# Plain fp32 head projections from unsplit weights, and value streams convolved on TensorE

## The chip, the cores and the metric

The kernel runs on the 8 NeuronCores of one Trainium2 chip. The metric is the device time of the slowest core in microseconds. Each core computes one half of the 512 tokens of one of four sequences and does not talk to the others. A core has TensorE (matmuls, its results go to PSUM, eight banks of 128 x 512 fp32), VectorE, ScalarE, GpSimd and SyncE, which issues most DMA transfers.

## The reference, cut to what matters

Two layers, each a gated delta-rule attention with a feed-forward beside it. Of the attention, with 16 key heads and 32 value heads of 128:

```python
mixed = x @ W_qkv                      # x is layer-normed, 256 wide
z = x @ W_z
xp = jnp.pad(mixed, ((0, 0), (KW - 1, 0), (0, 0)))
conv = sum((xp[:, i:i + Tt, :] * conv_w[:, i] for i in range(KW)))   # KW = 4
q, k, v = jnp.split(jax.nn.silu(conv), [KEY_DIM, 2 * KEY_DIM], axis=-1)
...
def step(S, inp):                      # over the tokens, per head
    qt, kt, vt, gt, bt = inp
    S = S * jnp.exp(gt)[..., None, None]
    pred = jnp.einsum('bhk,bhkv->bhv', kt, S)
    u = (vt - pred) * bt[..., None]
    S = S + jnp.einsum('bhk,bhv->bhkv', kt, u)
    return (S, jnp.einsum('bhk,bhkv->bhv', qt, S))
```

The output is normalized, gated with `silu(z)` and multiplied by `W_out`. The first layer's feed-forward is a mixture of six experts, the second's has its weights looked up from a table of 16 values by index.

## The kernel before

All is fp32, channels on partitions and 512 tokens along the free axis for projections. A key head belongs to two value heads, so "a head" `a` has five streams beside the key: q (0), two values (1, 2), two gates z (3, 4), made in the order `ORDER = (3, 0, 4, 1, 2)`. Four heads make a group, four groups a layer; a group is processed in four chunks of 128 tokens. The second layer gives out only the last two chunks, so its q and z streams are 260 and 256 columns wide.

Each layer has a `prologue` and `delta_attention`. The **prologue** normalizes x, projects and convolves the 16 keys (`project`, `convolve_keys`, `products`: a loop over heads with two PSUM banks in turn), solves small triangular blocks on GpSimd, computes the feed-forward (`experts` at lines 666 and 680; in the first layer also `Decode`, which looks up the second layer's weight table in slices of 480 columns: `top_bit` and `merge` on VectorE, `make_pairs` on ScalarE), and then makes the streams of heads 0 to 3. **`delta_attention`** has 16 iterations, one for each group and chunk (`it`, with `G, c = divmod(it, 4)`); in each of the first twelve it also makes the five streams of head `it + 4`, called the fill.

`HeadProjections` holds this work. The weights and the transposed x are split in a high part of type `float32r` and a low rest: `split_high` (line 231, ScalarE copies 512 and 768 columns) and `split_low` (238, VectorE subtracts). `project` (260) then makes, for each half `k` of the 256 channels, three matmuls:

```python
pairs = ((high, self.m.x_high), (high, self.m.x_low), (low, self.m.x_high))
for n in terms:
    wt, xt = pairs[n]
    ins = self.nc.tensor.matmul(self.bank(a, t)[:, 0:HALO + SEQ - at], wt[:, k, t, :], xt[:, k, at:],
                                start=(k == 0 and n == 0), stop=(k == KD - 1 and n == 2))
```

`begin_conv` (269, ScalarE) scales the bank by the last tap into the output tile, `convolve` (286, VectorE) adds the other three taps from the bank, `silu_conv` (292) and `silu_z` (299) finish. The keys do the same at lines 643, 751, 1016 and 756, from weights split at 743 and 874. The prologue's heads use five banks and two sets of weights, `delta_attention` two banks.

The order on every engine is written out by hand in `body` of each engine's block. On TensorE an iteration is: blocks (1474), fill of stream 0, `Xd` (1488), key turn (1426), fill of 4, `W` turns (1500, 1506), query turn (1435), fill of 1, corner (1519), fill of 2, state products (1530, 1536), key products (1441), y (1548), state and output (1556, 1561), stream 3 of the next head, turns of the output (1580), output weights (1589), value turn (1455). ScalarE copies y (1727) after `silu_conv(1)` and, in a group's first iteration, after the scaling of `wo` (1722); it squares queries for 1441 at 1611. VectorE computes `vn` (1859) between 1530 and 1548, the diagonals `diag_b` (1780), the decay (1790), the gate (1829) and the residual (1897).

Of the kernel before, what the change touches and what calls it, by code (L numbers as in the profile page):

```python
# [7 lines left out]
F32R = mybir.dt.float32r  # L8
# [53 lines left out]
BLOCKS_OUT = (0, 2)  # L62
LN_EPS, NORM_EPS, RMS_EPS = 1e-5, 1e-6, 1e-6
# [25 lines left out]
class Decode:  # L89


    def __init__(self, nc, sb, sem, pairs, idx, bits, top):
        self.nc, self.pairs, self.idx, self.bits, self.top = nc, pairs, idx, bits, top
        self.lut, self.step = sb("lut", [P, LUT]), sb("lut_step", [P, PAIRS])
        self.lut_in, self.idx_in, self.stored = sem("lut_in"), [sem("idx_in_0"), sem("idx_in_1")], [sem("slice_out_0"), sem("slice_out_1")]
        self.step_ok, self.bits_ok, self.top_ok, self.pairs_ok, self.merged = (sem(x) for x in (
            "lut_step_ok", "bits_ok", "top_bit_ok", "pairs_ok", "merged"))
# [9 lines left out]
    def load(self, sp, d, s):  # L107
        if s >= 2:
            sp.wait_ge(self.bits_ok, 3 * (s - 1))
            sp.wait_ge(self.top_ok, s - 1)  # L110
        sp.dma_start(self.idx[:, s % 2, 0:self.width(s)], d["idx"][:, self.columns(s)]).then_inc(self.idx_in[s % 2], 16)
# [6 lines left out]
    def top_bit(self, dve, s):  # L118

        n = self.width(s)  # L120
        dve.wait_ge(self.idx_in[s % 2], 16 * (s // 2 + 1))
        if s >= 2:
            dve.wait_ge(self.pairs_ok, PAIRS * (s - 1))
        self.nc.vector.tensor_scalar(self.top[s % 2][:, 0:n], self.idx[:, s % 2, 0:n], PAIRS - 0.5, None,
# [14 lines left out]
    def merge(self, dve, s):  # L139
# [4 lines left out]
        for level in range(3):  # L144
            self.nc.vector.tensor_scalar(self.bits[:, level, 0:n], self.idx[:, s % 2, 0:n], 1 << level, None,
# [12 lines left out]
class AttentionTiles:  # L158
# [3 lines left out]
    def __init__(self, sb, m, L):  # L162
        self.w_raw = sb("w_raw", [P, KD, PROJS, P])
        self.w_high = sb("w_high", [P, KD, PROJS, P], F32R)
        self.w_low = sb("w_low", [P, KD, PROJS, P], F32R)
        self.taps = sb("taps", [P, KHEADS, CONVS, TAPS])
        self.q_all = sb("q_all", [P, 2, LANE, SEQ])
# [4 lines left out]
class HeadProjections:  # L172
# [3 lines left out]
    def __init__(self, nc, m, L, d, tiles, sem, pj, first, odd=None):  # L176
        self.nc, self.m, self.L, self.d, self.first, self.pj = nc, m, L, d, first, pj
        self.banks = pj.shape[1]
        self.out_at = P * out_from(L)
        self.taps = tiles.taps  # L180
        even = [tiles.w_raw[:, :, :, :], tiles.w_high[:, :, :, :], tiles.w_low[:, :, :, :]]
        self.w_raw, self.w_high, self.w_low = zip(even, odd) if odd else zip(even)
        self.held = len(self.w_raw)
        self.q_all, self.v_all, self.z_out = tiles.q_all, tiles.v_all, tiles.z_out

        self.split_before = 1 if first else 0
        self.w_in, self.w_high_ok, self.w_low_ok = [sem("w_in_even"), sem("w_in_odd")], sem("w_high_ok"), sem("w_low_ok")
# [8 lines left out]
    def bank(self, a, t):  # L196
        return self.pj[:, self.made(a, t) % self.banks, :]

    def conv_of(self, a, t):

        G, b = divmod(a, LANE)
        return self.q_all[:, G % 2, b, :] if t == 0 else self.v_all[:, G % 2, t - 1, b, :]

# [7 lines left out]

    def load_weights(self, sp, a):
        done = a - self.first - self.split_before
        if done >= self.held:
            sp.wait_ge(self.w_low_ok, 2 * (done - self.held + 1))
        sp.dma_start(self.w_raw[a % self.held], self.d[f"wx{self.L}"][a]).then_inc(self.w_in[done % 2], 16)
# [7 lines left out]
    def split_high(self, act, a, lo, hi):  # L224

        done = a - self.first - self.split_before
        act.wait_ge(self.w_in[done % 2], 16 * (done // 2 + 1))

        if a - self.first >= self.held:
            act.wait_ge(self.proj_mm, PROJS * (a - self.first - self.held) + (PROJS if lo == 0 else LAST_Z))  # L230
        self.nc.scalar.activation(self.w_high[a % self.held][:, :, lo:hi, :], self.w_raw[a % self.held][:, :, lo:hi, :],
                                  ACT.Copy).then_inc(self.w_high_ok, 1)

    def split_low(self, dve, a, lo, hi):
        done = a - self.first - self.split_before
        dve.wait_ge(self.w_high_ok, 2 * done + (2 if lo == 0 else 1))
        at = a % self.held
        self.nc.vector.tensor_tensor(self.w_low[at][:, :, lo:hi, :], self.w_raw[at][:, :, lo:hi, :],
                                     self.w_high[at][:, :, lo:hi, :].bitcast(F32), ALU.subtract).then_inc(self.w_low_ok, 1)

    def project(self, pe, a, t, k, terms=(0, 1, 2)):

        if k == 0 and terms[0] == 0:
            split = a - self.first - self.split_before
            if split >= 0:
                pe.wait_ge(self.w_low_ok, 2 * split + (2 if t < CONVS else 1))

            if self.made(a, t) >= self.banks:
                r, n = divmod(self.made(a, t) - self.banks, PROJS)
                before = ORDER[n]  # L250
                if before < CONVS:
                    pe.wait_ge(self.conved, CONVS * r + before + 1)
# [3 lines left out]
        high, low = self.w_high[a % self.held], self.w_low[a % self.held]  # L256
        pairs = ((high, self.m.x_high), (high, self.m.x_low), (low, self.m.x_high))
# [1857 lines left out]
```

## Time and profile before

| | |
|---|---|
| median of 3 runs | 1250.88 us (1242.9 to 1252.5) |
| the profiled execution | 1249.84 us, its span on the slowest core 1248.0 us |
| spans of the 8 cores | 1228.9 to 1248.0 us |
| mean granted TensorE clock | 0.882 to 0.900 of full |
| first prologue | 0 to about 238 us |
| first `delta_attention` | iterations 0 to 11: 238 to 589 us; 12 to 15: to 684 |
| second prologue | 684 to about 860 us |
| second `delta_attention` | iterations 0 to 11: 860 to 1160 us; 12 to 15: to 1243 |

The time of a kernel is its slowest core's. Busy time is the union of an engine's instructions; a matmul's record ends later than its successor begins, so TensorE's busy time holds these tails too. PEld is the loading of weights, which lies beside the matmuls. A plain fp32 matmul is two records.

### The profile page before, as it was taken

Reading aid. Unit: us, or ns where it says so; the run is one execution under the profiler, and the core shown is the slowest. Engines: PE = TensorE matmul, PEld = TensorE weight load, DVE = VectorE, ACT = ScalarE, POOL = GpSimd, SP = SyncE. Lnnn points to the kernel's source line nnn. Section 1 sums busy time; section 2 is a strip of 40 time slices with the busy share of each in tenths; the row PEclk is TensorE's granted clock in tenths of the full one; section 3 lists DMA queues with packets and bytes.
Section 4 is the critical chain, followed back from the end, with each engine's and each line's share of the span. In section 5 each row is a group of like instructions: output and inputs, shape, how many; then the busy total and the mean of one; then the engine's idle time right before and its main releaser. Section 6 shows DMA issues by size and latency. Waiting matters only on the chain. (4 is left out here: it accounts for less than half of the span.)

```text
span 1248.0 us, 21987 instructions; the slowest of 8 cores (1228.9 to 1248.0 us)
## 1 busy us (share of the span) xinstructions
PE 977.7 (78%) x7236; PEld 823.0 (66%) x7236; DVE 957.8 (77%) x1917; ACT 751.1 (60%) x2199; POOL 464.6 (37%) x625
## 2 busy tenths in 40 slices
PE   4759745689889989998886657845789789788786
PEld 3545534477778877787786546634677677677675
DVE  8795976589888988887764868566888788789574
ACT  3647864476676668676653454344767666865742
POOL 1173000565166507650221009207533842951020
PEclk9979877699999999998988687886899899989888
DMA  6764331743663355353430376426355344544530
GB/s 176 194 165 117 106 131 55 186 132 117 165 159 112 117 166 154 124 184 93 127 95 5 142 207 167 129 90 179 100 185 179 101 140 157 166 118 127 143 98 9
DMA packets 197280, 165.93 MB, mean 133 GB/s; under 512 B 101584, under 2 KB 168016, under 8 KB 195792
## 3 DMA queue, kind: packets, MB, share of 16 engines
q1 hardware_dynamic: 180272, 156.14, 43.6%
q10 hardware_dynamic: 16896, 8.39, 2.3%
q8 instruction: 59, 0.97, 0.3%
q14 instruction: 53, 0.43, 0.1%
HBM read 119.54 MB, written 44.92 MB: 132 GB/s over the span
## 5 line engine op out<-in xcount | busy, mean ns | idle before, releaser
L1951 POOL TENSOR_TENSOR fac_l<-den_l,powers 128x4 f32<-128x4 f32 x48 | 47.8, 1008 | 245.5 <-DVE den_l L1887 245.4
L1146 POOL TENSOR_TENSOR late_t_l<-late_t_l,late_step_l 128x30 f32<-128x30 f32 (+9 forms) x180 | 114.2, 635 | 14.1
L1144 POOL TENSOR_TENSOR late_step_l<-late_k,late_t_l 128x30 f32<-128x30 f32 (+9 forms) x180 | 108.0, 600 | 13.0
L286 DVE SCALAR_TENSOR_TENSOR v_all_l<-pj_l,taps_l,v_all_l 128x511 f32<-128x511 f32 x144 | 107.0, 743 | 7.4 <-ACT v_all_l L269 4.0
L1943 POOL TENSOR_TENSOR qd_l<-q_all_l,row_runs_l 128x512 f32<-128x512 f32 x40 | 53.2, 1352 | 148.3 <-PE kk_l L1441 137.3
L260 PE MATMUL pj_l<-x_high,w_high_l 128*128 128x512 f32 (+2 forms) x240 | 101.2, 421 | 7.9 <-DVE q_all_l L286 4.0
L1548 PE MATMUL gb_l<-vn_l,X_l 128*128 128x128 f32 x512 | 75.3, 306 | 22.0 <-DVE vn_l L1859 14.6
L1589 PE MATMUL gb_l<-wo_l,gT_l 128*128 128x256 f32 x384 | 89.6, 384 | 2.8 <-ACT Z_l L1743 2.7
L260 PE MATMUL pj_l<-x_high,w_low_l 128*128 128x512 f32 (+2 forms) x240 | 90.1, 375 | 1.3 <-DVE W_l L1841 1.0
L260 PE MATMUL pj_l<-x_low,w_high_l 128*128 128x512 f32 (+2 forms) x240 | 90.2, 376 | 0.0
L1897 DVE SCALAR_TENSOR_TENSOR x<-gb_l,fac_l,x 128x256 f32<-128x256 f32 x192 | 77.4, 476 | 14.5 <-POOL fac_l L1951 14.0
L1790 DVE TENSOR_TENSOR_SCAN decay_l<-row_gains_l,diag_b_l 128x512 f32<-128x512 f32 x64 | 82.1, 1323 | 7.5 <-DMA row_gains_l<-rows_dram 7.5
L1727 ACT ACTIVATE y_l<-gb_l 128x512 f32<-128x512 f32 x64 | 37.7, 597 | 83.1 <-PE gb_l L1548 82.9
L1548 PEld LDWEIGHTS gb_l<-vn_l,X_l 128*128 128x128 f32 x512 | 69.4, 215 | 27.1 <-DVE vn_l L1859 17.8
L1930 POOL TENSOR_SCALAR late_t_l<-late_k 128x1024 f32<-128x1024 f32 x6 | 22.3, 3718 | 163.5 <-POOLq L86 163.5
L1841 DVE TENSOR_SCALAR W_l<-gb_l 32x128 f32<-32x128 f32 x128 | 36.7, 287 | 60.1 <-PE gb_l L1488 57.1
L1016 DVE SCALAR_TENSOR_TENSOR keys_l<-bk_l,key_taps_l,keys_l 128x511 f32<-128x511 f32 (+2 forms) x96 | 71.2, 747 | 11.8 <-ACT keys_l L751 9.4
L1589 PEld LDWEIGHTS gb_l<-wo_l,gT_l 128*128 128x128 f32 x384 | 70.1, 190 | 15.3 <-ACT Z_l L1743 6.5
L1637 ACT ACTIVATE vn_l<-kk_l,ncol_l 128x128 f32<-128x128 f32 x256 | 69.8, 399 | 0.0
L1556 PE MATMUL gb_l<-y_l,ke_l 128*128 128x128 f32 x384 | 58.5, 307 | 12.1 <-ACT y_l L1727 12.0
L292 ACT ACTIVATE v_all_l<-v_all_l 128x512 f32<-128x512 f32 x64 | 40.2, 628 | 45.7 <-DVE v_all_l L286 45.6
L1859 DVE SCALAR_TENSOR_TENSOR vn_l<-gb_l,run,vn_l 128x128 f32<-128x128 f32 x192 | 52.2, 342 | 19.9 <-PE gb_l L1530 19.8
(233 smaller groups left out, 2858.8 us busy)
## 6 DMA issues: line engine op xcount, KB each, us to landing
w_raw_l<-in_wx SPq DMA_DIRECT2D x28, 640.0 KB, 4.7
row_gains_l<-rows_dram SPq DMA_DIRECT2D x32, 512.0 KB, 6.3
row_runs_l<-rows_dram SPq DMA_DIRECT2D x32, 512.0 KB, 7.7
zT_l<-z_dram SPq DMA_DIRECT2D x24, 512.0 KB, 5.2
k_dram<-keys_l ACTq DMA_DIRECT2D x32, 256.0 KB, 3.3
kk_dram<-key_kkS_l SPq DMA_DIRECT2D x32, 256.0 KB, 3.1
z_dram<-z_out_l SPq DMA_DIRECT2D x32, 256.0 KB, 2.8
kT_l<-k_dram SPq DMA_DIRECT2D x32, 256.0 KB, 3.4
```

The costliest lines, as they stand in the source:

```text
L260: ins = self.nc.tensor.matmul(self.bank(a, t)[:, 0:HALO + SEQ - at], wt[:, k, t, :], xt[:, k, at:], start=(k == 0 and n == 0), stop=(k == ...
L286: self.nc.vector.scalar_tensor_tensor(out, src, self.taps[:, a, t, i:i + 1], out, ALU.mult, ALU.add).then_inc(self.tap if i else self.conv ...
L1016: nc.vector.scalar_tensor_tensor(out, pk[:, h % 2, 0:SEQ - back], taps[:, h, i:i + 1], out, ALU.mult, ALU.add).then_inc(key_tap if i else ...
L1144: ops.tensor_tensor(prod, bcast(K[:, j, j + 1:], 2, j), bcast(t[:, j, 0:j], 1, below), ALU.mult).then_inc(solve, 1)
L1146: ops.tensor_tensor(t[:, j + 1:, 0:j], t[:, j + 1:, 0:j], prod, ALU.subtract).then_inc(solve, 1)
L1548: ins = nc.tensor.matmul(gb[:, 0, g, bank(b)], X[:, g, bank(b)], vn[:, g, bank(b)], start=True, stop=True)
L1556: ins = nc.tensor.matmul(gb[:, 0, g, bank(b)], ke[:, g, bank(b)], y[:, g, bank(b)], start=True, stop=True)
L1589: ins = nc.tensor.matmul(gb[:, b // 2, g, (b % 2) * DIM:(b % 2 + 1) * DIM], gT[:, g, bank(b)], wo[:, b, g, :], start=True, stop=True)
L1637: ins = nc.scalar.activation(vn[:, g, bank(b)], kk[:, g, bank(b)], ACT.Copy, scale=ncol[:, b:b + 1])
L1790: nc.vector.tensor_tensor_scan(decay[:, g, :], gains[:, g, :], diag_b[:, g, :], 0.0, ALU.mult, ALU.add).then_inc(decay_ok, 1)
L1897: nc.vector.scalar_tensor_tensor(xt, gb[:, b // 2, g, (b % 2) * DIM:(b % 2 + 1) * DIM], fac[:, g, b:b + 1], xt, ALU.mult, ALU.add).then_in ...
L1943: nc.gpsimd.tensor_tensor(qd[:, g, :, :], queries(it + 1), by4(runs[:, (it + 1) % 2, g, :]), ALU.mult).then_inc(qd_ok[g], 1)
```

## The change

Weights and x are no longer split: `project` makes one plain fp32 matmul for each half of the channels, and the key weights are all loaded at once. The value streams are convolved on TensorE (both in `delta_attention`, stream 2 alone in the prologue): ScalarE copies the bank to `raw`, VectorE spreads the four taps to diagonal matrices, four plain matmuls with shifted reads of `raw` add up in the same bank, and `silu_conv` reads the bank. The heads of the prologue get all eight banks as these come free, and `silu_conv` of a head's value streams stands in the next head's turn. The index slices have four buffers in place of two, the head weights a ring of three.

```diff
-    def split_high(self, act, a, lo, hi):
...
-    def split_low(self, dve, a, lo, hi):
...
-        for n in terms:
-            wt, xt = pairs[n]
-            ins = self.nc.tensor.matmul(self.bank(a, t)[:, 0:HALO + SEQ - at], wt[:, k, t, :], xt[:, k, at:],
-                                        start=(k == 0 and n == 0), stop=(k == KD - 1 and n == 2))
+        ins = self.nc.tensor.matmul(self.bank(a, t)[:, 0:HALO + SEQ - at], self.w[:, a % WEIGHT_RING, k, t, :],
+                                    self.m.xT[:, k, at:], start=(k == 0), stop=(k == KD - 1))
...
+        if t in self.on_pe:
+            n = self.nth(a, t)
+            if n >= TAP_RING:
+                act.wait_ge(self.tap_mm, n - TAP_RING + 1)
+            self.nc.scalar.activation(self.raw[:, n % TAP_RING, HALO:], self.bank(a, t), ACT.Copy).then_inc(self.raw_ok, 1)
...
+    def spread_taps(self, dve, a, t):
+        n = self.nth(a, t)
+        if n >= TAP_RING:
+            dve.wait_ge(self.tap_mm, n - TAP_RING + 1)
+        self.nc.vector.tensor_tensor(self.tap_diag[:, n % TAP_RING, :, :], bcast(self.m.eye[:, :], 1, TAPS),
+                                     bcast(self.taps[:, a, t, :], 2, P), ALU.mult).then_inc(self.diag_ok, 1)
+
+    def convolve_on_pe(self, pe, a, t):
+        n = self.nth(a, t)
+        pe.wait_ge(self.diag_ok, n + 1)
+        pe.wait_ge(self.raw_ok, n + 1)
+        for i in range(TAPS):
+            ins = self.nc.tensor.matmul(self.bank(a, t), self.tap_diag[:, n % TAP_RING, i, :],
+                                        self.raw[:, n % TAP_RING, i:i + SEQ], start=(i == 0), stop=(i == TAPS - 1))
+        ins.then_inc(self.tap_mm, 1)
...
@@ prologue @@
+        free_from = (0, 1, 4, 7) + ((2, 3, 5, 6) if L == 0 else (5, 2, 3, 6))
+        heads = HeadProjections(nc, m, L, d, tiles, sem, [bk[:, i, :] for i in free_from], first=0, held=0, on_pe=(2,))
...
                 for a in range(LANE):
-                    for n, t in enumerate(ORDER):
+                    for t in ORDER:
...
                         for k in range(KD):
                             heads.project(pe, a, t, k)
+                        if a > 0 and t == ORDER[1]:
+                            heads.convolve_on_pe(pe, a - 1, 2)
+                heads.convolve_on_pe(pe, LANE - 1, 2)
...
@@ delta_attention, TensorE @@
                     if not last and gives(it + 1):
                         key_products(it + 1)
+                    if a < KHEADS and c > 0:
+                        heads.convolve_on_pe(pe, a, 1)
 
                     for g in range(GROUPS):
...
                         ins.then_inc(y_mm[g], 1)
+                    if a < KHEADS and c == 0:
+                        heads.convolve_on_pe(pe, a, 1)
...
                             ins.then_inc(o_mm[g], 1)
+                    if a < KHEADS:
+                        heads.convolve_on_pe(pe, a, 2)
                     if a + 1 < KHEADS:
                         for k in range(KD):
                             heads.project(pe, a + 1, ORDER[0], k)
```

## Rows read from the trace of the kernel before

**Rows 1.** page, part 1: busy us, share of span, number of instructions

```profile
PE 977.7 (78%) x7236; PEld 823.0 (66%) x7236; DVE 957.8 (77%) x1917; ACT 751.1 (60%) x2199; POOL 464.6 (37%) x625
```

**Rows 2.** stages: us, busy PE PEld DVE ACT POOL, granted clock, DMA, GB/s

```profile
238.20:588.90 350.70, 321.83 (x2610) 271.92 (x2610) 295.80 (x616) 244.33 (x821) 171.22 (x223) 0.96 0.47 138
588.90:684.00 95.10, 79.36 (x712) 72.13 (x712) 58.99 (x150) 51.98 (x208) 19.16 (x17) 0.87 0.29 89
859.80:1160.40 300.60, 252.48 (x2250) 219.41 (x2250) 249.86 (x526) 203.02 (x652) 150.23 (x208) 0.94 0.48 143
1160.40:1243.00 82.60, 64.25 (x604) 58.70 (x604) 47.99 (x122) 42.48 (x160) 12.45 (x11) 0.86 0.32 90
```

**Rows 3.** waits of TensorE, 238:589 and 860:1160: total, times, longest

```profile
PE kk_l L1441 <- ACT kk_l L1611: 7.3, 3, 2.4
PE kk_l L1435 <- ACT q_all_l L292: 6.8, 3, 2.3
PE gb_l L1556 <- ACT y_l L1727: 3.7, 2, 2.2
...
PE gb_l L1548 <- DVE vn_l L1859: 11.2, 8, 3.1
PE gb_l L1556 <- ACT y_l L1727: 8.4, 3, 3.4
PE gb_l L1580 <- DVE gT_l L1829: 6.8, 9, 1.4
```

**Rows 4.** TensorE in order of time: start, us; float32r, 512 and 256 columns

```profile
297.14 0.39 PE L260 MATMUL pj_l<-x_high,w_high_l 128*128 128x512 f32 x1
297.37 0.40 PE L260 MATMUL pj_l<-x_low,w_high_l 128*128 128x512 f32 x1
...
885.62 0.28 PE L260 MATMUL pj_l<-x_low,w_high_l 128*128 128x256 f32 x1
885.74 0.28 PE L260 MATMUL pj_l<-x_high,w_low_l 128*128 128x256 f32 x1
```

**Rows 5.** TensorE in order of time: trains of plain fp32 matmuls

```profile
108.68 3.60 PE L666 MATMUL bk_l<-xnT_l,w_l 128*88 128x512 f32 x8
...
929.23 3.62 PE L1589 MATMUL gb_l<-wo_l,gT_l 128*128 128x256 f32 x16
```

**Rows 6.** groups by line and shape: count, busy us, mean ns, idle before

```profile
L286 DVE SCALAR_TENSOR_TENSOR v_all_l<-pj_l,taps_l,v_all_l 128x511 f32<-128x511 f32 x48 | 35.2, 733 | 4.0 <-ACT v_all_l L269 4.0
L1780 DVE TENSOR_TENSOR diag_b_l<-eye,bcol_l 128x512 f32<-128x512 f32 x64 | 45.2, 748 | 1.1
L238 DVE TENSOR_TENSOR w_low_l<-w_raw_l,w_high_l 128x768 fp32r<-128x768 f32 x28 | 27.6, 985 | 0.0
L238 DVE TENSOR_TENSOR w_low_l<-w_raw_l,w_high_l 128x512 fp32r<-128x512 f32 x28 | 22.3, 797 | 8.1 <-ACT w_high_l L231 8.1
...
L231 ACT ACTIVATE w_high_l<-w_raw_l 128x768 fp32r<-128x768 f32 x28 | 23.3, 831 | 0.0
L231 ACT ACTIVATE w_high_l<-w_raw_l 128x512 fp32r<-128x512 f32 x28 | 17.4, 622 | 6.7 <-DMA w_raw_l<-in_wx 6.7
```

**Rows 7.** ScalarE in order of time, in an iteration that opens a group

```profile
369.66 1.99 ACT L1722 ACTIVATE wo_l<-wo_l,normw_l 128x2048 f32<-128x2048 f32 x1
```

**Rows 8.** prologues: waits of VectorE and TensorE, then instructions by time

```profile
DVE lane_tt_l L124 <- DMA v_all_l<-in_idx: 10.6, 1, 10.6
...
PE bk_l L260 <- DVE wk_low_l L238: 17.7, 3, 11.9
...
147.77 0.99 PE L260 MATMUL bk_l<-x_high,w_high_l 128*128 128x512 f32 x1
...
216.20 0.63 ACT L292 ACTIVATE v_all_l<-v_all_l 128x512 f32<-128x512 f32 x1 [1.45 <-DVE v_all_l L286]
...
794.54 0.38 PE L260 MATMUL bk_l<-x_high,w_high_l 128*128 128x256 f32 x1
...
840.21 0.63 ACT L292 ACTIVATE v_all_l<-v_all_l 128x512 f32<-128x512 f32 x1 [1.59 <-DVE v_all_l L286]
```

More of the change, by code:

```diff
@@ L7 @@
 F32 = mybir.dt.float32
-F32R = mybir.dt.float32r
 I32 = mybir.dt.int32
@@ L62 @@
 BLOCKS_OUT = (0, 2)
+WEIGHT_RING = 3
+HELD = 2
+TAP_RING = 2
+IDX_RING = 4
 LN_EPS, NORM_EPS, RMS_EPS = 1e-5, 1e-6, 1e-6
@@ L202, in conv_of, with nth, on_dve @@
         return self.q_all[:, G % 2, b, :] if t == 0 else self.v_all[:, G % 2, t - 1, b, :]
+    def nth(self, a, t):
+        return len(self.on_pe) * (a - self.first) + self.on_pe.index(t)
+    def on_dve(self, a, t):
+        rest = [u for u in range(CONVS) if u not in self.on_pe]
+        return len(rest) * (a - self.first) + rest.index(t)
     def start(self, t):
@@ L210, in lead, with loads @@
         return HALO + 1 if t == 0 and self.out_at else 0
+    def loads(self, a):
+        return (a - self.first - self.held) // WEIGHT_RING + 1
     def load_weights(self, sp, a):
[L213 to L216, printed above, removed]
+        done = a - self.first - WEIGHT_RING
+        if done >= 0:
+            sp.wait_ge(self.proj_mm, PROJS * (done + 1))
+        sp.dma_start(self.w[:, a % WEIGHT_RING, :, :, :], self.d[f"wx{self.L}"][a]).then_inc(self.w_in[a % WEIGHT_RING], 16)
     def store_gates(self, sp, a, g):
@@ L222, in store_gates, with project @@
                      self.z_out[:, g, self.out_at:].rearrange("p (c n) -> p c n", n=P)).then_inc(self.z_stored[g], 16)
-    def split_high(self, act, a, lo, hi):
[L226 to L232, printed above, removed]
-    def split_low(self, dve, a, lo, hi):
[L235 to L249, printed above, removed]
+    def project(self, pe, a, t, k):
+        if k == 0:
+            if t == ORDER[0] and a - self.first >= self.held:
+                pe.wait_ge(self.w_in[a % WEIGHT_RING], 16 * self.loads(a))
+            if self.made(a, t) >= len(self.banks):
+                r, n = divmod(self.made(a, t) - len(self.banks), PROJS)
                 before = ORDER[n]
-                if before < CONVS:
-                    pe.wait_ge(self.conved, CONVS * r + before + 1)
+                if before in self.on_pe:
+                    pe.wait_ge(self.v_silu, GROUPS * r + before)
+                elif before < CONVS:
+                    pe.wait_ge(self.conved, self.on_dve(self.first + r, before) + 1)
                 else:
@@ L576, in _ @@
                     sp.wait_ge(heads.z_stored[g], 16 * LANE)
+                for a in range(LANE, LANE + HELD):
+                    sp.wait_ge(heads.w_in[a % WEIGHT_RING], 16 * heads.loads(a))
                 if L == 0:
@@ L602, in turn_x @@
                             ins.then_inc(rest_turned, 1)
-                    pe.wait_ge(copied, KD)
+                    for k in range(KD):
+                        pe.wait_ge(copied[k], 1)
                     pe.wait_ge(consts, 64)
@@ L1109, in _ @@
                 for a in range(LANE):
-                    heads.convolve(dve, a, 0)
-                    if a == 0:
-                        dve.wait_ge(k_mm, KHEADS)
-                    heads.split_low(dve, a + 1, CONVS, PROJS)
-                    for t in range(1, CONVS):
+                    for t in range(CONVS):
                         heads.convolve(dve, a, t)
-                    heads.split_low(dve, a + 1, 0, CONVS)
             @block.gpsimd
@@ L1195, in delta_attention @@
         fac = sb("fac", [P, GROUPS, LANE])
-        heads = HeadProjections(nc, m, L, d, tiles, sem, ps("pj", [P, 2, SEQ]), first=LANE)
+        pj = ps("pj", [P, 2, SEQ])
+        heads = HeadProjections(nc, m, L, d, tiles, sem, [pj[:, i, :] for i in range(2)], first=LANE, held=HELD,
+                                on_pe=(1, 2))
         kk = ps("kk", [P, 2, WIDE])
@@ L1460, in body, with fill @@
                     a = it + LANE
-                    def fill(n, k=range(KD), terms=(0, 1, 2)):
+                    def fill(n, k=range(KD)):
                         if a < KHEADS:
                             for kd in k:
-                                heads.project(pe, a, ORDER[n], kd, terms)
+                                heads.project(pe, a, ORDER[n], kd)
                     if outs(it) > 0:
```

234 lines of the change are left out of this document (92 added, 142 removed).

## The prediction, written before the changed kernel was run

> **What bounds the kernel now.** First the busy shares of the page: TensorE 78%, VectorE 77%, ScalarE 60% [rows 1]. No engine is full over the whole span, so the stages have to be read apart. The table by stage [rows 2] has, for each layer, the twelve iterations of `delta_attention` that project a head of a later group beside the recurrence (heads 4 to 15), and the four after them that project none. In the first layer's twelve the matmuls are busy 321.8 of 350.7 us, VectorE 295.8, ScalarE 244.3: TensorE is idle for 2.4 us of a 29.2 us iteration. In the second layer it is 252.5 of 300.6, VectorE 249.9: 4.0 idle of 25.05. The table of waits of these stretches [rows 3] tells where the idle time is: little of it is one wait in every iteration, much of it comes once in four (three times in a layer, 2 to 3 us each), in the iteration that opens a group. So anything added to TensorE's stream in these 24 iterations lengthens them, save what falls into those 29 and 48 us.
>
> **The price of a product.** Now a 512-column product is three `float32r` matmuls, and consecutive ones start 0.23 us apart: 0.69 us per 128 rows of depth; at 256 columns they start 0.12 apart, 0.36 [rows 4]. A plain fp32 matmul is two records in this trace. The experts' first layer (line 666, four products, eight records) takes 3.60 us, of which some 0.16 is the last one's tail (a record of 0.39 whose successor starts after 0.23), so 0.43 a record, 0.86 a product. Line 1589 has sixteen records of 256 columns in 3.62: 0.216 each, 0.43 a product [rows 5]. So the plain form is dearer on TensorE: +0.17 us at 512 columns, +0.07 at 256, though it has fewer instructions. The Trainium skill ("FP8 and Floating Point Precision", TensorE Precision Notes) says that true fp32 makes four passes through the array. Scaled from the three-term row, four passes for three would be 0.92, and the added 1.7 below would be 2.3. The trace agrees on the direction and is a little below in size; the row is taken.
>
> **The change, part by part, in the 24 iterations.**
> Projections, first layer: 5 streams x 2 products x 0.17 = +1.7 us an iteration. Second: two value streams, 4 x 0.17 = 0.7, and the query and gate streams of 256 or 260 columns, 6 x 0.07 = 0.4, so +1.1.
> Convolutions: two value streams x 4 taps = 8 plain fp32 products of 512 columns, 8 x 0.86 = +6.9 us of TensorE in either layer. No operation of before has a tap matrix as its weights; its records are those of line 666 in shape and type, a low end is the one-record form (8 x 0.23 = 1.8), which I exclude as the operands are fp32, the high end the half clock (twice as much).
> That is +8.6 and +8.0 us: over 12 iterations each, +103 and +96.
> VectorE loses six tap instructions of 0.74 and the two subtractions of 0.80 and 0.99, and gets two spreads of the taps, like line 1780 at 0.75: 4.4 + 1.8 - 1.5 = 4.7 us less an iteration. ScalarE loses the two copies for the high halves (0.83 and 0.62) [rows 6]. Both lie beside TensorE, so I price these savings only by the waits they remove.
> Waits: in an iteration past the group's first, convolution 1 stands between the state products and the product that waits for `vn`, convolution 2 between the output products and the transposes that wait for the gate. They cover the waits for `vn` and the gated output. In the group's first iteration convolution 1 stands behind the y product, while ScalarE's queue has its `silu_conv(1)` ahead of the y copies, and between them the scaling of `wo`, 1.99 us [rows 7]. So TensorE ends convolution 1, and then waits for 0.6 + 2.0 + 0.6 and some 0.2 of semaphores = 3.4 us, where it waits 2 to 3 now; ahead of it, 1.8 stay of the 2.4 for the squares. That is three times a layer. First layer: 3 x 5.2 + 3 x 2.0 (the query turn that waits for this iteration's own head) + 9 x 0.4 = 25 of the 28.9 stay. Second: 3 x 4.9 + about 9 = 24 of 48.1. The bounds are none left and all left.
> On SyncE's queue a head's weights are asked for two heads ahead, behind products that are then a whole iteration old, so nothing is held up behind them; the bytes stay the same.
> So the twelve iterations gain 103 - 4 = +99 and 96 - 24 = +72 us. The eight iterations without a fill stay as they are.
>
> **The clock.** The granted clock is 0.96 and 0.94 of full in the two stretches [rows 2], so 14 and 18 us could come back at the most if no half-clock stretch were left (twice the missing share in time, half of it in cost). The Trainium skill ("TensorE: Matmul & The Clock Gate", Why this matters for your kernels) says that steady work keeps the clock full and idle gaps lose it. The trace agrees so far: 0.96 with 2.4 us idle an iteration, 0.94 with 4.0, 0.87 and 0.86 in the stretches without a fill. The group-opening waits stay, so I take -8, between 0 and -32.
>
> **The prologues.** Weight splits: on VectorE two lots of key weights and head 0's, some 4.5 us a layer while it convolves keys. Against it a key's projection is 0.34 longer, at two banks in turn; I take -1 a layer (between -6 and +6).
> Index slices: VectorE waits 10.6 us for the third [rows 8]; four slices loaded ahead remove that. Late next: ScalarE's pairs of the later slices, which VectorE then merges as they come, so I count on 6 to 10 of it.
> First heads: TensorE starts them at 147.8, ScalarE ends the last `silu` at 216.8, and 17.7 us of this are waits for split weights alone [rows 8]. TensorE's work for four heads becomes 4 x (10 x 0.86 + 4 x 0.86) = 48 us. The experts ended at 147.8; I put that at 140, as the late slice held up the same stages. With eight banks TensorE goes seven projections ahead (12 us), then waits for ScalarE, which has the decode first and copies the first value stream out at about 162 (the 167 at which it would now, less 5). 36 us are left, plus a few at half clock: it ends near 202, -15, the index slices included (between 0 and -25). Second layer: from 794.5 to 840.8 now [rows 8]; 4 x 9.5 = 38 us, no decode ahead: 834, -7 (0 to -12). Together the prologues give -24.
>
> **Sum.** 99 + 72 - 8 - 24 = +139. The profiled execution took 1249.8 us (span 1248.0), 1 below the median shown, so 1389 against it, and 1390 in a run like the median. I take 1388.
>
> **Rivals.**
> *The added work falls into the gaps:* no wait is left in the 24 iterations and the clock comes back. 103 - 29 = 74, 96 - 48 = 48, clock -24, prologues -24: 1324. For it: VectorE and ScalarE are freed by 4.7 and 1.5 us. Against: the group-opening waits hang on ScalarE's order.
> *More stalls:* the head start of the eight banks gives nothing (+24), and the group-opening waits run at half clock (2 us more, six times): 1425.
> *TensorE has room that busy time hides.* Weight loads are busy 271.9 of 350.7 and 219.4 of 300.6 us [rows 2]. If they were the measure, 6.5 and 6.8 us an iteration would be free, so +2.1 and +1.2 would show: 12 x 3.3 - 24 = +16, 1266. The Trainium skill ("Perfetto Trace Analysis", Identifying the Most-Contended Engine) judges TensorE's headroom by exactly this share. Against: the starts 0.23 apart in [rows 4] leave no room inside a projection.
> *Faster:* the loop is really VectorE's (its 295.8 us have dependent steps all along), and TensorE only follows. Then each of 24 iterations loses 4.7: 1250 - 113 - 24 = 1113. It decides if TensorE's stream, 35.4 us, were shorter than VectorE's chain, now at most 29.2: it would need half-price matmuls.
> *The change does little:* convolution products overlap others: within 1%.
>
> **How the numbers follow.** Forecast 0.56; gaps filled 0.19; more stalls 0.13; room by weight loads 0.05; faster 0.04; no change 0.03. A measurement of this kernel tells about 1% (12 us) from no change. Faster 0.04, same 0.03, slower 0.93. The forecast's own range is 1350 to 1425; the range takes in the gaps-filled case: 1320 to 1430.
>
> **What would show it.** Iterations of the first layer near 37 us and of the second near 31, TensorE busy over 90% in both stretches; tap products at 0.43 a record; VectorE's share of the twelve down to 65%; y copies late only in group-opening iterations; the wait for the index slice gone; heads of the prologue ending near 202. It is wrong if plain fp32 records at 512 columns start 0.23 apart, or if TensorE's idle share in the twelve stays at 8% or more.

## The result and the profile after

The changed kernel takes 1379.7 us (median of 4 runs, 1376.9 to 1387.0) against 1250.6 before: ratio 1.105, 95% interval 1.099 to 1.112. That is 129 us slower; the forecast was 138. The profiled execution's span is 1376.1 us, against 1248.0. Where a range below reaches far above its median, one run of it was disturbed and is not in the ratio.

The page of the kernel after, part 1 (busy us, share of the span, instructions), answers to [rows 1], and below it are two of its groups (form and count, then busy us, mean ns, and idle time before them):

```profile
PE 1177.1 (86%) x7300; PEld 814.0 (59%) x7300; DVE 815.4 (59%) x1725; ACT 692.0 (50%) x2125; POOL 461.2 (34%) x625
...
L287 PE MATMUL pj_l<-raw_l,tap_diag_l 128*128 128x512 f32 x384 | 175.1, 599 | 0.0
L318 ACT ACTIVATE v_all_l<-pj_l 128x512 f32<-128x512 f32 x48 | 28.7, 597 | 243.6 <-PE pj_l L287 243.6
```

TensorE has 199 us more to do, VectorE 142 us less. VectorE's saving has shortened nothing, and ScalarE, which now ends the value streams, waits 243.6 us in front of 48 instructions for the tap products. The diagonal matrices are 127 parts in 128 zeros, but a tap product takes as long as a projection's: both have records that start 0.43 us apart.

The same kernel by stage answers to [rows 2] (us, busy time of PE, PEld, DVE, ACT, POOL with their instructions, granted clock, DMA share, GB/s): the twelve iterations with a fill of each layer, and behind each those without one.

```profile
234.40:669.00 434.60, 414.75 (x2684) 281.89 (x2684) 249.94 (x546) 228.40 (x798) 173.08 (x223) 0.98 0.37 110
669.00:761.00 92.00, 77.64 (x697) 71.40 (x698) 54.07 (x139) 50.45 (x198) 16.86 (x15) 0.85 0.31 92
937.10:1291.50 354.40, 330.83 (x2324) 231.44 (x2324) 198.96 (x456) 183.24 (x630) 146.36 (x208) 0.99 0.40 119
1291.50:1371.00 79.50, 61.29 (x606) 55.65 (x604) 47.94 (x122) 42.35 (x160) 12.78 (x11) 0.89 0.31 92
```

TensorE is busy for 95% and 93% of the two stretches with a fill. The first grew by 83.9 us (PE's busy time by 92.9), the second by 53.8 (78.4). What remains idle is 19.9 and 23.6 us, and TensorE's waits in the same stretches, to be read against [rows 3] (total us, times, longest; the two layers are divided by the dots), say where:

```profile
PE gb_l L1543 <- ACT y_l L1712: 9.2, 3, 3.1
PE kk_l L1426 <- ACT kk_l L1600: 5.4, 3, 1.8
PE kk_l L1420 <- ACT q_all_l L318: 4.7, 3, 1.6
...
PE gb_l L1543 <- ACT y_l L1712: 9.2, 3, 3.1
PE kk_l L1411 <- ACT vn_l L1626: 4.7, 11, 0.6
PE gb_l L1533 <- ACT X_l L1669: 4.3, 3, 1.4
PE gb_l L1578 <- ACT Z_l L1728: 3.0, 3, 1.0
```

In the first layer nearly every entry has a count of three: the iterations that open a group. TensorE in order of time, in an iteration that opens none (start, us, count, and in brackets an idle stretch and its releaser):

```profile
361.33 1.06 PE L1426 MATMUL kk_l<-q_all_l,kT_l 128*128 128x128 f32 x8
362.23 3.60 PE L287 MATMUL pj_l<-raw_l,tap_diag_l 128*128 128x512 f32 x8
365.66 1.95 PE L1533 MATMUL gb_l<-vn_l,X_l 128*128 128x128 f32 x16
367.45 2.01 PE L1548 MATMUL gb_l<-ap_l,y_l 128*128 128x128 f32 x16
369.29 3.60 PE L287 MATMUL pj_l<-raw_l,tap_diag_l 128*128 128x512 f32 x8
372.73 1.88 PE L255 MATMUL pj_l<-xT,w_l 128*128 128x512 f32 x4
```

A convolution's train is 3.60 us long and starts the next group 3.43 us later, eight records of 0.43: the price that [rows 5] gave for line 666. No wait stands anywhere in it; TensorE simply has this much to do.

One profiled execution is one draw, so I use the median over its eight cores for each stage below. The starts are those of the copy of `copy_z32` on ScalarE, once in each iteration; "between" is the four iterations without a fill and the second prologue together (the medians of its two parts, split at the start of the sixteenth iteration, added).

| median of 8 cores, us | first prologue | fill, layer 0 | between | fill, layer 1 | rest | runs' median |
|---|---|---|---|---|---|---|
| before | 233.8 | 347.2 | 269.5 | 300.0 | 86.4 | 1250.6 |
| after | 228.5 | 434.0 | 267.7 | 356.2 | 85.6 | 1379.7 |
| convolutions on VectorE | 210.6 | 343.8 | 253.6 | 285.7 | 85.1 | 1189.0 |
| y copies first | 229.8 | 416.5 | 266.0 | 341.6 | 84.9 | 1350.5 |
| spread first | 222.2 | 432.0 | 264.3 | 356.2 | 87.7 | 1370.1 |
| both orders | 220.8 | 417.1 | 270.0 | 343.9 | 86.6 | 1347.6 |
| VectorE, five banks | 217.2 | 345.6 | 255.9 | 284.9 | 83.8 | 1201.4 |
| VectorE, y copies first | 212.0 | 340.0 | 254.4 | 280.4 | 85.0 | 1182.2 |
| VectorE, rounded products | 211.3 | 338.4 | 253.4 | 283.5 | 84.9 | 1184.5 |

### The profile page after: what moved, and what is told of

The parts are those of the page before. It is cut to its first block and busy times, and to the rows that moved or that the text cites. A ratio compares the mean times of both kernels' runs of the same rounds, so it can differ in the third digit from the quotient of the medians.

```text
span 1376.1 us, 21747 instructions; the slowest of 8 cores (1365.9 to 1376.1 us)
## 1 busy us (share of the span) xinstructions
PE 1177.1 (86%) x7300; PEld 814.0 (59%) x7300; DVE 815.4 (59%) x1725; ACT 692.0 (50%) x2125; POOL 461.2 (34%) x625
## 5 line engine op out<-in xcount | busy, mean ns | idle before, releaser
L255 PE MATMUL pj_l<-xT,w_l 128*128 128x512 f32 (+2 forms) x480 | 205.9, 551 | 2.2 <-DVE q_all_l L307 2.2
L287 PE MATMUL pj_l<-raw_l,tap_diag_l 128*128 128x512 f32 x384 | 175.1, 599 | 0.0
L318 ACT ACTIVATE v_all_l<-pj_l 128x512 f32<-128x512 f32 x48 | 28.7, 597 | 243.6 <-PE pj_l L287 243.6
L1924 POOL TENSOR_TENSOR qd_l<-q_all_l,row_runs_l 128x512 f32<-128x512 f32 x40 | 62.4, 1579 | 184.8 <-PE kk_l L1426 184.8
L255 PEld LDWEIGHTS pj_l<-xT,w_l 128*128 128x128 f32 x480 | 84.8, 193 | 61.2 <-issue 52.2
L287 PEld LDWEIGHTS pj_l<-raw_l,tap_diag_l 128*128 128x128 f32 x384 | 70.3, 193 | 70.5 <-issue 70.5
L1127 POOL TENSOR_TENSOR late_step_l<-late_k,late_t_l 128x30 f32<-128x30 f32 (+9 forms) x180 | 99.5, 553 | 13.0
L655 PE MATMUL bk_l<-xT,wk_l 128*128 128x512 f32 x128 | 70.8, 683 | 23.4 <-DVE keys_l L1011 23.3
L1578 PEld LDWEIGHTS gb_l<-wo_l,gT_l 128*128 128x128 f32 x384 | 69.6, 190 | 17.7 <-ACT Z_l L1728 10.0
L1533 PE MATMUL gb_l<-vn_l,X_l 128*128 128x128 f32 x512 | 67.3, 288 | 5.3 <-ACT X_l L1669 5.3
L1543 PE MATMUL gb_l<-y_l,ke_l 128*128 128x128 f32 x384 | 56.0, 297 | 18.4 <-ACT y_l L1712 18.4
L1805 DVE SCALAR_TENSOR_TENSOR S_l<-S_l,row_runs_l,gb_l 128x128 f32<-128x128 f32 x128 | 35.6, 343 | 57.4 <-PE gb_l L1543 57.1
```

The costliest lines, as they stand in the source:

```text
L287: ins = self.nc.tensor.matmul(self.bank(a, t), self.tap_diag[:, n % TAP_RING, i, :], self.raw[:, n % TAP_RING, i:i + SEQ], start=(i == 0), ...
L655: ins = nc.tensor.matmul(pk[:, h % 2, :], wk[:, G, b, k, :], xnT[:, k, :], start=(k == 0), stop=(k == KD - 1))
L1127: ops.tensor_tensor(prod, bcast(K[:, j, j + 1:], 2, j), bcast(t[:, j, 0:j], 1, below), ALU.mult).then_inc(solve, 1)
L1533: ins = nc.tensor.matmul(gb[:, 0, g, bank(b)], X[:, g, bank(b)], vn[:, g, bank(b)], start=True, stop=True)
L1543: ins = nc.tensor.matmul(gb[:, 0, g, bank(b)], ke[:, g, bank(b)], y[:, g, bank(b)], start=True, stop=True)
L1578: ins = nc.tensor.matmul(gb[:, b // 2, g, (b % 2) * DIM:(b % 2 + 1) * DIM], gT[:, g, bank(b)], wo[:, b, g, :], start=True, stop=True)
```

## The experiments

**Half of the change alone: projections plain, every convolution on VectorE.** The spread taps, the raw copies and the tap products go; plain fp32 from unsplit weights, the eight banks, the ring of four index slices and that of three head weights stay.

```diff
-        heads = HeadProjections(nc, m, L, d, tiles, sem, [bk[:, i, :] for i in free_from], first=0, held=0, on_pe=(2,))
+        heads = HeadProjections(nc, m, L, d, tiles, sem, [bk[:, i, :] for i in free_from], first=0, held=0, on_pe=())
...
-                                on_pe=(1, 2))
+                                on_pe=())
...
-                    if a < KHEADS and c > 0:
-                        heads.convolve_on_pe(pe, a, 1)
...
-                    if a < KHEADS:
-                        heads.convolve_on_pe(pe, a, 2)
...
```

> The changed kernel with all convolutions on VectorE again (no tap matrices, no raw copies), plain fp32 projections and the eight banks kept. Theory (TensorE's stream is the bound, and the tap products are four fifths of what was added): TensorE loses 6.9 us in each of 24 iterations, so the first layer's twelve fall from 36.2 to about 30 us each and the second's from 29.5 to about 26; the whole near 1250, within 1.5% of the kernel before. Rival (the longer iterations come mainly from the waits in the iteration that opens a group): those iterations stay about 5 us above the others and the whole stays above 1330.

Measured: 1189.0 us (1188.2 to 1198.8), ratio to before 0.956 (0.951 to 0.961). I had expected a time near that of before. The part of the change that I had priced at +33 us in the loops is a gain, and the whole loss, 191 us, is the convolutions'. Its two stretches with a fill:

```profile
215.80:560.90 345.10, 329.62 (x2492) 242.29 (x2492) 280.20 (x594) 230.29 (x799) 169.42 (x223) 0.99 0.47 138
814.60:1101.20 286.60, 256.61 (x2132) 201.38 (x2132) 233.55 (x504) 188.35 (x631) 145.28 (x208) 0.96 0.52 149
```

Against [rows 2] TensorE's busy time grows by 7.8 and 4.1 us, not by the 20 and 13 that the price of a product makes. The granted clock rose from 0.96 and 0.94 to 0.99 and 0.96, and the idle time fell from 28.9 and 48.1 to 15.5 and 30.0. Waits for a low half were only 3.7 us of that, in the second layer. The larger part that went are waits for engines that lost the splits' work: for VectorE's `vn` 3.4 and 11.2 us before, 0 and 2.8 here, for ScalarE's `silu` of the queries 6.8 and 4.8 in the first layer. That these engines are quicker because the splits are gone fits this, but was not tried by itself. Work that waits less was run at a higher clock. The prologues give 23 and 16 us more: VectorE no longer has subtractions in front of its convolutions, and TensorE runs the heads in three trains with two waits, where [rows 8] had 17.7 us of waits for low halves. TensorE, in order of time:

```profile
142.73 13.90 PE L255 MATMUL bk_l<-xT,w_l 128*128 128x512 f32 x32
160.36 3.06 PE L255 MATMUL bk_l<-xT,w_l 128*128 128x512 f32 x4 [3.73 <-ACT z_out_l L325]
165.85 21.88 PE L255 MATMUL bk_l<-xT,w_l 128*128 128x512 f32 x44 [2.42 <-DVE q_all_l L307]
```

They end at 187.7 us. The cost of the convolutions alone is the difference of the table's rows: +90.2 and +70.5 in the fills, where 12 x 8 x 0.86 = 83 was priced for each, and +18 and +14 in the prologues.

**One tap product of four.** In `delta_attention` a convolution on TensorE is the product of the last tap alone; the other three taps are left out.

```diff
-        for i in range(TAPS):
+        used = range(TAPS) if self.first == 0 else (HALO,)
+        for i in used:
...
```

> The changed kernel with one tap product in place of four for each value stream of the 24 iterations (the other three taps are left out of the result); raw copies, spread taps, order and waits as they are. Theory (TensorE's stream is the bound to the last): 6 of 8 products of 0.86 us go, 5.15 us an iteration, so 24 x 5.15 = 124 less 5 to 15 for waits that come back: 1260 to 1275. Rival (part of the tap products lies in waits that other engines set anyway): less than 90 us go, 1290 or more.

Measured: 1253.3 us in the one run, 126.5 below the changed kernel. The slowest core's twelve iterations, first layer then second:

```profile
232.00:604.10 372.10, 352.15 (x2540) 252.94 (x2540) 249.41 (x546) 228.84 (x798) 174.13 (x224) 0.98 0.43 128
870.20:1163.90 293.70, 270.63 (x2180) 205.23 (x2180) 202.04 (x456) 183.60 (x631) 152.41 (x208) 0.98 0.51 144
```

Six products fewer an iteration at 0.86 are 61.9 us over twelve; the stretches are 62.5 and 60.7 shorter. So a tap product costs its full price, with nothing hidden, and none of the 5 to 15 us that I had expected back as waits came. With VectorE 31 us freer than in the experiment before, both stretches are still 27 and 7 us longer than there; the two tap products that are left in an iteration are 20.6 us over twelve.

**y copies first.** In an iteration that opens a group, ScalarE does `silu_conv(1)` behind the two copies of y.

```diff
-                    if fill:
+                    if fill and c > 0:
                         heads.silu_conv(act, a, 1)
...
                                              scale=-1.0 if c else 1.0).then_inc(y_cp[g], 1)
+                    if fill and c == 0:
+                        heads.silu_conv(act, a, 1)
```

> The changed kernel, with ScalarE's silu of the first value stream moved behind the y copies in the iterations that open a group. Theory (in these TensorE waits for the scaling of wo and the y copies, which stand behind that silu, 3.1 us in each of six): the waits of line 1543 for ScalarE go from 9.2 us a layer to under 2, and the time falls by 12 to 18 us, to about 1364. Rival (the wait is made up for by later ones, or the granted clock falls for another reason): less than 5 us go.

Measured: 1350.5 us (1347.5 to 1444.1), ratio to before 1.082 (1.079 to 1.086), 29 us less than the changed kernel: more than the 12 to 18 expected, and more than the 18.4 us of waits that it removes. What TensorE does there in the changed kernel, and below the dots ScalarE:

```profile
251.26 4.00 PE L287 MATMUL pj_l<-raw_l,tap_diag_l 128*128 128x512 f32 x8
258.32 1.59 PE L1543 MATMUL gb_l<-y_l,ke_l 128*128 128x128 f32 x8 [3.06 <-ACT y_l L1712]
259.70 1.92 PE L1548 MATMUL gb_l<-ap_l,y_l 128*128 128x128 f32 x8
...
255.29 0.60 ACT L318 ACTIVATE v_all_l<-pj_l 128x512 f32<-128x512 f32 x1 [7.44 <-PE pj_l L287]
255.79 1.99 ACT L1709 ACTIVATE wo_l<-wo_l,normw_l 128x2048 f32<-128x2048 f32 x1
257.68 1.07 ACT L1712 ACTIVATE y_l<-gb_l 128x512 f32<-128x512 f32 x2
```

ScalarE idles 7.4 us for the tap products, and only then comes to work whose input was ready all along: 0.6, the scaling of `wo`, and the first y copy, behind which TensorE waits 3.06. The trains behind the wait then run slower: eight records of line 1548 take 1.92 us here and 1.06 at 262.73 in the same iteration. The experiment's two stretches:

```profile
231.30:648.70 417.40, 406.69 (x2684) 275.81 (x2684) 247.23 (x546) 229.24 (x798) 174.50 (x224) 1.00 0.40 115
917.80:1259.30 341.50, 327.01 (x2324) 229.57 (x2324) 200.13 (x456) 183.89 (x630) 146.57 (x208) 1.00 0.41 122
```

The same 2684 and 2324 matmuls are busy 8.1 and 3.8 us less, and the granted clock is 1.00: a wait of 3 us costs itself and some 2 us of lower clock behind it. 18.4 + 11.9 = 30, the measured 29.

**Spread first.** In the prologue VectorE spreads the taps ahead of its two convolutions, and ScalarE copies head 0's raw stream before it waits for the decode.

```diff
-                    for t in range(CONVS):
+                    for t in (2, 0, 1):
                         heads.convolve(dve, a, t)
...
                     if a == 0:
+                        heads.begin_conv(act, a, 2)
+                    if a == 0:
...
```

> The changed kernel, with VectorE spreading the taps of the prologue's heads ahead of the two convolutions it does, and ScalarE copying head 0's raw stream before it waits for the decode. Theory (TensorE's 13.5 us wait after its first seven projections ends with the spread taps, which stand behind two convolutions, not with the eight banks or ScalarE alone): the wait ends near 162 in place of 169.9, and the first prologue is 5 to 8 us shorter, 1372 to 1375. Rival (the heads are bound by what follows, ScalarE's queue or the stores of z): the wait is shorter and the prologue ends at the same time, within 2 us.

Measured: 1370.1 us (1368.5 to 1374.2), ratio to before 1.099 (1.096 to 1.103), 9.6 less than the changed kernel; the first prologue is 6 us shorter in the median of the cores, 9.5 on the slowest. Of these 9.5 some 2.3 were there before the edit can act: the heads started at 141.97 us in place of 144.24. TensorE in the changed kernel's first prologue, and below the dots its VectorE:

```profile
144.24 12.19 PE L255 MATMUL bk_l<-xT,w_l 128*128 128x512 f32 x28
169.91 5.49 PE L287 MATMUL bk_l<-raw_l,tap_diag_l 128*128 128x512 f32 x8 [13.48 <-DVE tap_diag_l L278]
175.24 8.75 PE L255 MATMUL bk_l<-xT,w_l 128*128 128x512 f32 x20
...
164.71 2.32 DVE L307 SCALAR_TENSOR_TENSOR q_all_l<-bk_l,taps_l,q_all_l 128x511 f32<-128x511 f32 x3 [0.96 <-ACT q_all_l L270]
166.94 2.31 DVE L307 SCALAR_TENSOR_TENSOR v_all_l<-bk_l,taps_l,v_all_l 128x511 f32<-128x511 f32 x3
169.17 0.68 DVE L278 TENSOR_TENSOR tap_diag_l<-eye,taps_l 128x512 f32<-128x512 f32 x1
```

Eight banks let TensorE run seven projections ahead; then it stands for 13.5 us in front of the first tap product, for a matrix that needs 0.68 us and no input from the heads, but that VectorE makes behind two convolutions. In the experiment that wait is 8.1 us, until VectorE is through with the decode (161.6) and has spread the taps, and the last tap product ends at 202.2 in place of 212.0, of which 2.3 are the earlier start:

```profile
162.28 6.24 PE L287 MATMUL bk_l<-raw_l,tap_diag_l 128*128 128x512 f32 x8 [8.12 <-DVE tap_diag_l L278]
...
198.49 3.67 PE L287 MATMUL bk_l<-raw_l,tap_diag_l 128*128 128x512 f32 x8 [0.78 <-ACT raw_l L268]
```

**Both orders.** The edits of the last two together.

> The changed kernel with both reorderings together: silu_conv(1) behind the y copies in the group-opening iterations, and in the prologue the spread of the taps ahead of VectorE's two convolutions with head 0's raw stream copied before the decode. Alone they took 29.3 us (1379.7 to 1350.5) and 9.6 us (to 1370.1) off. Theory: they lie in different stages, so they add up: 1340.8 us, between 1335 and 1346; the first twelve iterations near 417 and 341 us, the first prologue near 225. Rival: part of the 9.6 only moved the cores' clock or the start of the loop, and the sum is 1347 to 1351.

Measured: 1347.6 us (1340.2 to 1356.1), ratio to before 1.082 (1.074 to 1.090). The median lies outside the theory's 1335 to 1346 and in the rival's range. But the four runs are 1340.2, 1340.4, 1354.8 and 1356.1: two are at the sum. The profiled one is of the other two, and there four cores ran the second prologue about 10 us slower. Core 5, then core 6 of that execution, while TensorE is full:

```profile
core 5: us, PE busy (x) PEld busy (x) DVE busy (x) ACT busy (x) POOL busy (x), PEclk, DMA share, GB/s
840.00:860.00 20.00, 20.00 (x65) 13.01 (x65) 6.81 (x11) 1.53 (x4) 1.28 (x5) 0.81 0.11 39
...
core 6: us, PE busy (x) PEld busy (x) DVE busy (x) ACT busy (x) POOL busy (x), PEclk, DMA share, GB/s
840.00:860.00 20.00, 20.00 (x67) 12.32 (x67) 10.85 (x18) 6.13 (x14) 0.00 (x0) 1.00 0.20 49
```

So the orders add up where that clock is not met, by two runs of four; that it slowed the fourth run too is likely, as its cores 2 and 3 are the long ones with a mean clock of 0.92 and 0.93, but no trace shows it. The clock of 0.81 is told of in the last section.

**Five banks.** The first experiment with the heads of the prologue in five banks, as before the change.

```diff
-        free_from = (0, 1, 4, 7) + ((2, 3, 5, 6) if L == 0 else (5, 2, 3, 6))
+        free_from = (2, 3, 4, 5, 6)
```

> All convolutions on VectorE and plain projections as in the first experiment (1189.0 us), but the prologue's heads turn in five PSUM banks (2 to 6), as before the change, in place of eight. It separates what eight banks give from what the missing weight splits give: the prologues of that experiment were 22 and 20 us shorter than before the change. Theory: TensorE goes ahead seven projections of 1.72 us in the first layer while ScalarE is at the decode; with five banks it goes ahead four, so 3 x 1.7 = 5 us more in the first layer, and 0 to 3 in the second, where no decode is in the way: 1194 to 1197 us. Rival A: the banks give nothing, as VectorE's and ScalarE's chain per head sets the end: 1189. Rival B: the banks give most of the 42 us: 1215 or more.

Measured: 1201.4 us (1198.3 to 1202.8), ratio to before 0.964 (0.960 to 0.968): the three banks are worth 12.4 us, more than the theory's 5 to 8, though the intervals of the two kernels touch (0.961 and 0.960). By the table 6.6 of them are in the first prologue, as worked out; the other stages differ by +1.8, +2.3, -0.8 and -1.3, with two cores of the profiled execution at a clock of 0.81 for part of it, and I have no other mechanism for the rest. So the larger part of the first experiment's 57 us, some 45, is left for the plain products without splits, the index ring, the larger ring of weights and the later place of `silu_conv` together; these were not separated.

**VectorE, y copies first.** The first experiment with the reordering of the third.

> All convolutions on VectorE, plain projections (1189.0 us), and silu_conv(1) moved behind the y copies in the iterations that open a group. There TensorE waits for the y copies 2.5 us in two iterations of the first layer and 7.2 us in three of the second. Theory: these 9.7 us go, less 1 to 3 that come back as a later wait for the value stream: 1180 to 1183 us, and with the clock near 1 in the second layer perhaps 2 less. Rival: VectorE's chain (281 of 345 us busy) sets the iteration, and what is saved at y returns at vn or gT: 1187 to 1190.

Measured: 1182.2 us (1179.7 to 1267.0), ratio to before 0.948 (0.945 to 0.951). It is the fastest kernel of this study, 64 us below the 1245.8 of the kernel before that was run beside it. The gain over the first experiment is 6.8 us, near the low side of the theory: the waits for y fell from 2.5 and 7.2 us to 0.5 and 1.2, while that for `ap` in the second layer grew from 6.3 to 8.3.

**Rounded products.** The first experiment, with float32r triples in `delta_attention` that need no splits: one rounded set of weights and one rounded x serve for all heads, and the same product is summed three times, so the output isn't the reference's.

```diff
+        for n in range(3 if self.first else 1):
...
+                wt, xt = self.wr[:, t, :], self.xr[:, k, at:]
```

> All convolutions on VectorE (1189.0 us), and in delta_attention each projection product is three float32r products as before the change, but from one set of weights and one x, rounded once at the start of the layer, so that there are no splits per head; the output of these projections isn't the reference's (one head's weights serve for all, and the product is summed three times). It measures what plain fp32 costs there against float32r without the splits. Theory of the prediction's price (0.86 against 0.69 us a product at 512 columns, 0.43 against 0.36 at 256): 12 x 1.7 = 20 us less in the first layer's twelve iterations and 12 x 1.1 = 13 in the second's, and 1 to 2 us more at the start of each layer for the rounding: the twelve near 325 and 274 us, the whole 1157 to 1162. Rival: TensorE has slack there, and the stretch is set by VectorE's and ScalarE's chain: the twelve stay within 5 us of 345 and 287, the whole 1180 to 1192.

Measured: 1184.5 us (1181.8 to 1190.2), ratio to before 0.952 (0.947 to 0.957), 4.6 below plain products: the runs of the two overlap, and the stretches tell more. The rival holds. The two stretches:

```profile
215.30:556.00 340.70, 316.14 (x2610) 266.82 (x2610) 282.12 (x594) 231.08 (x799) 169.20 (x223) 0.98 0.51 140
815.20:1097.50 282.30, 244.16 (x2250) 212.05 (x2250) 231.49 (x504) 189.49 (x631) 145.41 (x208) 0.97 0.52 149
```

TensorE has 13.5 and 12.5 us less to do than with plain products, but the stretches are only 4.4 and 4.3 shorter; its idle time rises from 15.5 and 30.0 to 24.6 and 38.1. So with the convolutions on VectorE the loop is near the balance of the engines: in the first layer a third of the saving counts between 27.5 and 26.3 us of TensorE's work an iteration (329.6 / 12, 316.1 / 12), where between 34.6, the changed kernel, and 29.3, the one-tap kernel, all of it counted. Where the one turns into the other was not measured.

## Why the prediction came out as it did

*The bound.* Right: what is added to TensorE's stream in the 24 iterations lengthens them. Weight loads are busy for only 281.9 of 434.6 us while TensorE is full, so the rival that read its room from them fell. The Trainium skill ("Perfetto Trace Analysis", Identifying the Most-Contended Engine) judges TensorE's headroom by that share, beside the operations done against the peak; this trace speaks against the share here, at 65%. The rival in which VectorE sets the loop fell as well: it was freed by 46 and 51 us in the two stretches, and they grew.

*The price of a tap product*, 0.86 us: right, by the trains of 3.60 us and by the one-tap experiment.

*The price of the plain projections*, +20 and +13 us: right as work of a full TensorE, wrong as time of a loop that isn't full. In the changed kernel, where TensorE is full, the sum of the added work was right: 103 priced for the first layer, 92.9 more busy time and most of the rest made up by the clock. In the loop without the convolutions plain products cost 4.4 and 4.3 us against rounded ones, and against before that loop got 5.6 and 14.0 us shorter. So the same price, carried over to that half of the change, gave an expectation that was 61 us too high.

*Waits in the loop.* Those of group-opening iterations were foreseen with their cause and size: 3.4 each for y (3.1 measured), 1.8 for the squares (1.8), 2.0 for the query turn (1.6). The smaller ones of the first layer fell away, so 19.9 us stay and not 25. In the second it is 23.6 for 24; y has 9.2 of it, and the rest stood in the prediction as 1.5 an opening iteration and "about 9" without their parts, so this nearness is partly luck. The waits for `vn` and the gate, 11.2 and 6.8 us, are gone from the second layer, as the convolutions were said to cover them.

*The clock.* Mis-sized: -8 was taken between 0 and -32. It went from 0.96 and 0.94 to 0.98 and 0.99; added work less added busy time is 10 and 18 us, so up to -28; the missing shares alone (0.04 x 350.7 less 0.02 x 434.6, 0.06 x 300.6 less 0.01 x 354.4) give 5 and 14, about -20. I had let the opening waits hold it down everywhere, and they do so only behind themselves: the third experiment priced that at 12 us for six waits. With it and the smaller waits the fills add 84 + 54 = 138 us where 171 - 8 = 163 stood.

*The prologues.* -24 forecast, and on the slowest core -3.8 and, with the last iteration of the first layer, -5.9. Two steps failed, both in the first. The key phase was put at -1, and ends 4.5 us later: the last key convolution ends near 95.3 in place of 90.8, though VectorE has no more splits there (in the median of the cores it is 2.3 us later). The traces say where: at 55 us both kernels are level within 0.3, then VectorE waits 3.4 us longer for `lane_k`, blocks of the key products that SyncE's queue brings back from memory. VectorE before and after, and below the dots SyncE's queue before and after:

```profile
60.59 0.19 DVE L1028 TENSOR_SCALAR lane_n_l<-lane_k_l 128x32 f32<-128x32 f32 x1 [2.76 <-DMA lane_k_l<-own_dram]
64.25 0.19 DVE L1023 TENSOR_SCALAR lane_n_l<-lane_k_l 128x32 f32<-128x32 f32 x1 [6.15 <-DMA lane_k_l<-own_dram]
...
52.55 2.07 SPq L489 DMA_DIRECT2D lane_k_l<-own_dram  x2
...
53.72 0.85 SPq L231 DMA_DIRECT2D w_l<-in_wx  x1
54.68 1.61 SPq L508 DMA_DIRECT2D lane_k_l<-own_dram  x2
```

The load is asked for 2.1 us later, 1.0 of it for 640 KB of head weights that SyncE now asks for just ahead of it, and lands 8.6 us after its issue in place of 6.6. On the eight cores this wait is 1.1 to 2.8 us before and 3.7 to 6.6 after. That the weights' load is what delays it is read from this order and was not tried. The index slices did give what was counted on: the heads start at 144.2 and not at 147.8, though the keys end 4.5 later. And the start of the first tap product was put at 162, by ScalarE's raw copy; it came at 169.9. The copy itself ends at 166.2, 4 us late, and the other 3.7 are the spread of the taps behind VectorE's two convolutions, which the text had not counted. From there TensorE takes 42 us, where 36 "plus a few at half clock" stood: a wait of 2.0 and two tap trains that are each nearly 2 us longer, at a granted clock of 0.66 and 0.68, make up the rest, so the last one ends at 212.0 and not near 202. With the spread first it is 202.2, with the 2.3 us of earlier start in it. The wait for the third index slice is gone, as predicted.

*The sum.* -25 in the loops and +14 in the prologues nearly cancel: the nearness of 1388 to 1380 is better than the steps were.

*What would show it.* Iterations came at 36.2 and 29.5 us on the average, for 37 and 31; the two shares of TensorE were over 90%. VectorE's share, "down to 65%", is 58% and 56%: the terms of the sum themselves give (295.8 - 56) / 444 = 54%, so that number was not worked out from them.

## What to carry to other kernels

Before work moves from one engine to another, compare its price on both: here six VectorE instructions of 0.74 us (4.4) less two spreads (1.5) were bought with 6.9 us of the engine that was already the fuller one. A change of two parts is worth running in its halves, since the loss of one can hide the gain of the other. In an in-order queue, put what waits for late work behind what is ready, and build operands that depend on nothing before the work that others wait for.

## What the runs showed of the hardware

**A clock of 0.81.** In two of the profiled executions (five banks, cores 2 and 3; both orders, cores 2 to 5) stretches of the second layer ran at a granted clock of 0.81, in which TensorE was busy without a break, and the records of 512 columns in one train start 0.53 us apart where they start 0.43 apart at 1.00. It isn't a mixture of the levels of 1.2 and 2.4 GHz, as every record is longer by the same share (30.11 to 24.42 below). The train of 80 on core 3 of the five-bank kernel, and the same in the first experiment, are

```profile
770.46 30.11 PE L255 MATMUL bk_l<-xT,w_l 128*128 128x256 f32 x80
...
767.17 24.42 PE L255 MATMUL bk_l<-xT,w_l 128*128 128x256 f32 x80
```

The Trainium skill ("TensorE: Matmul & The Clock Gate", Seeing it yourself) tells of a limiter that takes a whole die to 13/16 of the clock when three or more of its cores run dense matmuls. The size agrees (0.81), but here only cores 2 and 3 of the first die were in it while core 0 had 1.00, and the first twelve iterations of the changed kernel, with TensorE 95% busy on all cores, show 0.98 or 0.99.

**VectorE and GpSimd at the same time.** One of VectorE's small multiplies became slower though nothing of it was changed. Its group in the first layer's fill, after, and in order of time one pair of them with what GpSimd ran:

```profile
L1786 DVE TENSOR_TENSOR corner_a_l<-kkS_l,decay_l 64x256 f32<-64x256 f32 x24 | 19.6, 818 | 0.4
...
290.93 1.85 DVE L1786 TENSOR_TENSOR corner_a_l<-kkS_l,decay_l 64x256 f32<-64x256 f32 x2
...
290.29 3.64 POOL L1924 TENSOR_TENSOR qd_l<-q_all_l,row_runs_l 128x512 f32<-128x512 f32 x2 [0.84 <-PE kk_l L1426]
```

Before, a pair took 0.86 us and the 24 instructions 10.0 us, 415 ns each; after, 19.6. A pair of 1.85 us has one of 0.41 and one of 1.41, which lies across the end of GpSimd's first multiply and the start of its second. Of six pairs in that layer's first iterations the five that meet this multiply all have one instruction of 1.4, and the sixth, with GpSimd idle, has 0.41 and 0.42. Here it lies beside TensorE's work and costs nothing; it is also why VectorE was freed by 45.9 us in this stretch and not by 56.
